# Expert stage pipelined: search for the top eight moved ahead, halves summed by VectorE, dense tiles in the gaps of the normalisation, choice in 16 bits

## What was changed

- The search is split. Its first part (`find`: maxima and indices of a score tile) is done two chunks ahead, between the sums of the expert outputs at a chunk's end, for chunks 2 and 3 of the four; chunk 1's is done ahead of the loop. The score products go to other PSUM banks.
- VectorE adds the halves of a scattered bank (`total`), one straight from PSUM; ScalarE copies only the other half. Between these sums VectorE builds the cells in four blocks instead of eight and takes their maxima. GpSimd keeps the multiplication.
- The choice of cell numbers (`select`) is done in 16-bit numbers, with no part on GpSimd.
- Of the eight dense tiles, the fourth, the fifth and the last three stand at new places in TensorE's order, and ScalarE does all eight Gelus ahead of the sigmoids of the gates, where five came after the root.
- TensorE no longer waits for the last sum of a chunk before it starts the next.

`cells`, `best` and `places` are the old loops of the search, split.

```diff
-        gbank = flat + [hps[1][:]]
+        trflat = trps[:].rearrange("p a b t -> p (a b t)")
+        gbank = flat + [trflat]
+        simb = [trflat, hps[0][:], hps[1][:], trflat]
         hbank = [(hps[0][:], hps[1][:]), (flat[0], flat[1])]
         ybank = [yps[:], sim[1][:].rearrange("p (n d) -> p n d", d=D)]
-        GI = 3
+        GI, GA, GB = 3, 2, 4
...
                 def products(j):
-                    def total(k):
-
-                        pool.wait_ge(ev_ok, SB * j + k + 1)
-                        if k >= 2:
-                            pool.wait_ge(p_ok, SB * j + k - 1)
-                        nc.gpsimd.tensor_tensor(sm[:, k % 2], ev[:, k % 2, 0], ev[:, k % 2, 1], ALU.add).then_inc(sum_ok, 1)
-
-                    total(0)
                     for k in range(SB):
...
-                        if k + 1 < SB:
-                            total(k + 1)
                         pool.wait_ge(sum_ok, SB * j + k + 1)
                         g = gg[:, :, 2 * a:2 * a + 2, q * SLOTS:(q + 1) * SLOTS].rearrange("r c b t -> r b c t")
-                        nc.gpsimd.tensor_tensor(g, sm[:, k % 2], g, ALU.mult).then_inc(p_ok, 1)
-
-                positions(0)
...
-                    positions(j + 1)
...
-                        nc.scalar.activation(ev[:, k % 2].rearrange("r w b c s -> r (w b c s)"), flat[k % 2], ACT.Copy).then_inc(ev_ok, 1)
+                        nc.scalar.activation(ev[:, k % 2], sps[k % 2][:, 0], ACT.Copy).then_inc(ev_ok, 1)
...
+                def chunk(j, n, n2):
+                    if n2 is not None:
+                        act.wait_ge(sim_ok, TG * n2)
+                        normed(n2)
                     evictions(j)
...
                         act.wait_ge(o_mm, j + 1)
-                        dense(n, 0, GI)
+                        dense(n, 0, GA)
                     act.wait_ge(x2_mm, j + 1)
                     nc.scalar.activation(x2T[:], sim[0][:], ACT.Copy).then_inc(x2T_ok, 1)
+                    if n is not None:
+                        dense(n, GA, GB)
                     act.wait_ge(xh_mm, j + 1)
                     nc.scalar.activation(xh, hps[0][:], ACT.Copy, scale=coef[:, 0:1]).then_inc(xh_ok, 1)
+                    if n is not None:
+                        dense(n, GB, CC)
                     for k, (gate, bank) in enumerate(((gx, hps[1][:]), (ga, yps[:].rearrange("p n d -> p (n d)")))):
                         act.wait_ge(gate_mm, 2 * j + k + 1)
                         nc.scalar.activation(gate, bank, ACT.Sigmoid, bias=bg[:, k:k + 1]).then_inc(gate_ok, 1)
...
-                    if n is not None:
-                        dense(n, GI, CC)
                     hidden(j, 0, EARLY)
...
+                def find(n, g):
+                    dve.wait_ge(sim_ok, TG * n + g + 1)
+                    hold(2 * g)
+                    for p in range(2):
+                        for h in range(H):
+                            rows = simb[g][:, (p * H + h) * NK:(p * H + h + 1) * NK]
+                            last = nc.vector.max(s8[p][:, g * H + h], rows)
+                    last.then_inc(find_ok, 1)
+                    dve.wait_ge(find_ok, TG * n + g + 1)
+                    hold(2 * g + 1)
+                    for p in range(2):
+                        for h in range(H):
+                            rows = simb[g][:, (p * H + h) * NK:(p * H + h + 1) * NK]
+                            last = nc.vector.max_index(i8[p][:, g * H + h], s8[p][:, g * H + h], rows)
+                    last.then_inc(top_ok, 1)
...
+                def numbers(n, link):
                     dve.wait_ge(top_ok, TG * n + TG)
                     nc.vector.tensor_scalar(f8[0], i8[0][:], float(NK), None, ALU.mult)
                     link(nc.vector.tensor_copy(f8[1], i8[1][:]))
-                    after()
...
+                def cells(x, link, after):
+                    i, m_, w = CELL_BLOCKS[x]
+                    lo = sum(b[1] * b[2] for b in CELL_BLOCKS[:x])
+                    if x == 0:
+                        after()
+                    for dst, src in ((cand, s8), (ecell, f8)):
+                        block = [P, HG, m_, w]
+                        last = nc.vector.tensor_tensor(dst[:, :, lo:lo + m_ * w].rearrange("p r (i c) -> p r i c", c=w),
+                                                       src[0][:, :, i:i + m_, None].to_broadcast(block),
+                                                       src[1][:, :, None, 0:w].to_broadcast(block), ALU.add)
+                    if x == len(CELL_BLOCKS) - 1:
+                        link(last)
...
+                def best(x, link, after):
+                    if x == 0:
+                        after()
+                        hold(2 * TG)
+                    for r in range(H * x, H * x + H):
                         last = nc.vector.max(sc8[:, r], cand[:, r])
-                    link(last)
-                    after()
-                    hold()
+                    if x == TG - 1:
+                        link(last)
+                def places(link, after):
+                    after()
+                    hold(2 * TG + 1)
                     for r in range(HG):
                         last = nc.vector.max_index(pk[:, r], sc8[:, r], cand[:, r])
                     link(last)
-                    after()
-                    nc.vector.tensor_copy(pkf, pk[:]).then_inc(pkf_ok, 1)
+                def choose(n, link, after):
+                    after()
+                    nc.vector.tensor_copy(pos, pk[:].rearrange("p r k -> p (r k)")[:, :, None].to_broadcast([P, HG * TOPK, 2]))
                     link(nc.vector.tensor_copy(zr[:], sc8[:, :, 0]))
                     after()
                     nc.vector.tensor_tensor(wsm[:], sc8[:], zr[:, :, None].to_broadcast([P, HG, TOPK]), ALU.subtract).then_inc(sc_ok, 1)
+                def total(j, k):
+                    dve.wait_ge(ev_ok, SB * j + k + 1)
+                    if k >= NSM:
+                        dve.wait_ge(p_ok, SB * j + k - NSM + 1)
+                    nc.vector.tensor_tensor(sm[:, k % NSM], sps[k % 2][:, 1], ev[:, k % 2], ALU.add).then_inc(sum_ok, 1)
+                def totals_and_cells(j, n, made):
+                    link, after = links(n, step_ok, PER, made)
+                    for k in range(SB):
+                        total(j, k)
+                        if k == 1:
+                            numbers(n, link)
+                        elif 2 <= k < 2 + len(CELL_BLOCKS):
+                            cells(k - 2, link, after)
+                        elif 2 + len(CELL_BLOCKS) <= k < 2 + len(CELL_BLOCKS) + TG:
+                            best(k - 2 - len(CELL_BLOCKS), link, after)
+                    places(link, after)
+                    choose(n, link, after)
...
+                        at = slice(g * H * TOPK, (g + 1) * H * TOPK)
+                        wide_ = [P, H * TOPK, NCELL // 2, 2]
+                        last = nc.vector.tensor_tensor(eq[:, at].rearrange("p r (c x) -> p r c x", x=2), pos[:, at, None, :].to_broadcast(wide_),
+                                                       iota_r[:, 0:NCELL].rearrange("p (c x) -> p c x", x=2)[:, None].to_broadcast(wide_),
+                                                       ALU.is_equal)
+                    link(last)
+                    after()
+                    for g in range(TG):
+                        found = eq[:, g * H * TOPK:(g + 1) * H * TOPK].rearrange("p (h k) c -> p h k c", k=TOPK)
+                        cells = ecell[:, g * H:(g + 1) * H, None, :].to_broadcast([P, H, TOPK, NCELL])
+                        last = nc.vector.tensor_tensor(found, found, cells, ALU.mult)
+                    link(last)
+                    after()
+                    link(nc.vector.tensor_tensor(eq[:, :, 0:NCELL // 2], eq[:, :, 0:NCELL // 2], eq[:, :, NCELL // 2:NCELL], ALU.add))
+                    after()
+                    nc.vector.tensor_reduce(esel, eq[:, :, 0:NCELL // 2], AX.X, ALU.add).then_inc(eqr_ok, 1)
...
-                    add_up(j)
+                    add_up(j, 0)
+                    add_up(j, 1)
+                    if n2 is not None:
+                        find(n2, 0)
+                        find(n2, 1)
+                        find(n2, 2)
+                    add_up(j, 2)
+                    if n2 is not None:
+                        find(n2, 3)
+                    add_up(j, 3)
+                    finish(j)
...
+                for g in range(TG):
+                    find(1, g)
+                with dve.Fori(0, STEPS - 2) as j:
+                    chunk(j, j + 1, j + 2)
+                chunk(STEPS - 2, STEPS - 1, None)
+                chunk(STEPS - 1, None, None)
...
+                def scatter(j):
                     pe.wait_ge(hot_ok, j + 1)
                     for k in range(SB):
                         a, q = k // BANKS, k % BANKS
                         if k >= 2:
-                            pe.wait_ge(ev_ok, SB * j + k - 1)
```

(122 more changed lines are left out.)

90 lines of the change are left out of this document (29 added, 61 removed).

## What the kernel has to compute

```python
# memory layer of layer 0: 8 heads, 32 x 32 keys, top 8
q = (xn @ w_q.T).reshape(b, n, 2, h, kd).transpose(2, 0, 1, 3, 4)
sim = jnp.einsum('pbnhd,hkpd->pbnhk', q, keys)
s, i = jax.lax.top_k(sim, k)
all_scores = (s[0][..., :, None] + s[1][..., None, :]).reshape(b, n, h, k * k)
all_idx = (i[0][..., :, None] * nk + i[1][..., None, :]).reshape(b, n, h, k * k)
scores, pk = jax.lax.top_k(all_scores, k)
idx = jnp.take_along_axis(all_idx, pk, axis=-1)
o = jnp.einsum('bnd,bnhkd->bnhk', inputs, key_in[idx])
o = jax.nn.gelu(o, approximate=False) * jax.nn.softmax(scores, axis=-1)
out0 = jnp.einsum('bnhk,bnhkd->bnd', o, key_out[idx])
...
# layer 1: recurrence h = ai * h + sqrt(1 - ai_sq) * xi, then
h = jax.nn.silu(jnp.einsum('td,edh->teh', xf, w1)) * jnp.einsum('td,edh->teh', xf, w3)
out1 = jnp.einsum('te,ted->td', cw, jnp.einsum('teh,ehd->ted', h, w2))
```

## Baseline

| | |
|---|---|
| median of three runs | 1163.68 us (1163.17 to 1168.18) |
| profiled execution, its own time | 1162.9 us |
| its span in the profile | 1161.1 us |
| PE (TensorE) busy | 872.7 us, 75% |
| DVE (VectorE) busy | 875.1 us, 75% |
| ACT (ScalarE) busy | 645.3 us, 56% |
| POOL (GpSimd) busy | 582.9 us, 50% |
| granted TensorE clock, mean | 0.876 |

### Profiler output for the unedited kernel

The page is one execution under the profiler, slowest core; times in us unless marked ns, Lnnn a source line. Parts: engine busy times, 40 slices in busy tenths (PEclk is TensorE's granted clock), DMA queues, the critical chain, the costliest instruction groups (busy, mean ns, idle before and its releaser), DMA issues.

```text
span 1161.1 us, 14839 instructions
## 1 busy us (share of the span) xinstructions
PE 872.7 (75%) x4736; PEld 511.3 (44%) x4736; DVE 875.1 (75%) x2288; ACT 645.3 (56%) x1122; POOL 582.9 (50%) x379
## 2 busy tenths in 40 slices
PE   3767549889888898746113699958898588975998
PEld 2323234444444444443003446645366444665465
DVE  5676368999999999555999989589894998911201
ACT  4367779999999999442212273333633246322532
POOL 0011138999999999500205435473453736534233
PEclk9878859999999999976657789977999779996799
DMA  2151143143342512016000000000000000000000
GB/s 80 38 147 75 75 127 91 55 110 109 79 128 58 133 40 56 1 53 237 1 0 2 1 0 1 1 20 0 0 0 20 1 0 0 0 20 1 1 1 10
DMA packets 21995, 51.42 MB, mean 44 GB/s; under 512 B 3902, under 2 KB 10977, under 8 KB 21545
## 3 DMA queue, kind: packets, MB, share of 16 engines
q1 hardware_dynamic: 21929, 50.66, 14.9%
HBM read 39.90 MB, written 10.75 MB: 44 GB/s over the span
## 4 chain that ended last, share of the span: by engine, by line
DVE 25%; PE 22%; issue 3%; ACT 3%; POOL 2%; DMA 0%; DVEq 0%; ACTq 0%; SPq 0%; POOLq 0%
DVE rone L1161 6%; PE hps L1376 4%; DVE i L1090 4%; PE sps L1376 3%; PE sim L1393 3%; PE yps L1393 3%; DVE cw L1172 2%; DVE s L1083 2%; DVE pk L1111 2%; DVE ecell L1099 1%; PE sps L1334 1%; DVE cand L1099 1%; DVE cw L1133 1%; POOL sm L931 1%; POOL gg L940 1%
## 5 line engine op out<-in xcount | busy, mean ns | idle before, releaser
L625 POOL TENSOR_TENSOR hc<-hst,cb 128x1024 f32<-128x1024 f32 x128 | 299.9, 2372 | 52.1 <-DVE hst L587 50.8
L587 DVE TENSOR_TENSOR_SCAN hst<-dA,dbx 128x1024 f32<-128x1024 f32 x128 | 286.2, 2274 | 9.1 <-issue 5.6
L922 POOL TENSOR_TENSOR hid<-hid,h 128x512 f32<-128x512 f32 x88 | 134.9, 1542 | 151.4 <-ACT h L993 151.4
L558 ACT ACTIVATE prod<-uT,BT 128x256 f32<-128x256 f32 x442 | 188.3, 494 | 4.1 <-PE dbx L507 3.6
L507 PEld LDWEIGHTS dbx<-ident,prod 128*128 128x128 f32 x1024 | 112.5, 143 | 147.8 <-DVE hst L587 90.8
L507 PE MATMUL dbx<-ident,prod 128*128 128x128 f32 x1024 | 142.1, 283 | 41.3 <-DVE hst L587 27.3
L569 ACT ACTIVATE dA<-dtr,Au 128x1024 f32<-128x1024 f32 x128 | 145.3, 1136 | 1.4 <-DVE hst L587 1.3
L531 PE MATMUL yps<-hc,red 128*64 128x512 f32 x512 | 137.7, 617 | 3.4 <-POOL hc L625 3.4
L969 ACT ACTIVATE ev<-sps 128x512 f32<-128x512 f32 x64 | 37.8, 597 | 123.0 <-PE sps L1356 86.0
L1161 DVE TENSOR_TENSOR rone<-ecell,iota_r 128x2048 f16<-128x2048 f16 x64 | 98.7, 1618 | 0.0
L931 POOL TENSOR_TENSOR sm<-ev 128x256 f32<-128x256 f32 x64 | 46.7, 731 | 100.2 <-ACT ev L969 92.4
(11 more groups left out here) (236 smaller groups left out, 1570.7 us busy)
## 6 DMA issues: line engine op xcount, KB each, us to landing
cb<-scr_c SPq DMA_DIRECT2D x64, 256.0 KB, 4.0
dtr<-scr_dt SPq DMA_DIRECT2D x32, 256.0 KB, 5.8
scr_xc<-xc SPq DMA_DIRECT2D x8, 512.0 KB, 3.1
scr_dt<-dt_t SPq DMA_DIRECT2D x8, 512.0 KB, 4.4
xch<-scr_xc SPq DMA_DIRECT2D x8, 512.0 KB, 4.9
w<-w_dram SPq DMA_DIRECT2D x1, 2816.0 KB
w<-w_dram SPq DMA_DIRECT2D x1, 1408.0 KB
scr_x<-x SPq DMA_DIRECT2D x2, 512.0 KB, 3.2
```

Of the source, the lines that this page charges most:

```text
L558: ins = nc.scalar.activation(out, u_, ACT.Copy, scale=b_)
L587: nc.vector.tensor_tensor_scan(hst[:, k % NH], dA[:, k % NA], dbx[k % 2][:], 0.0, ALU.mult, ALU.add).then_inc(scan_ok, 1)
L625: nc.gpsimd.tensor_tensor(hc[:, k % NHC], hst[:, k % NH], cb[:, g % NC_], ALU.mult).then_inc(hc_ok, 1)
L922: nc.gpsimd.tensor_tensor(h, h, h3[:, i % 2], ALU.mult).then_inc(hid_ok, 1)
```

## Forecast, written ahead of the run

The expert stage's four chunks of about 139 us were taken to wait in turn for VectorE and TensorE; -10 - 10 - 10.5 + 11 + 9 = -10.5, rounded to -10, gave 1154 us, range 1138 to 1170.

## Timing with the edit

Run time went down by 4.5%.

The changed kernel takes 1113.6 us (median of four runs, 1111.18 to 1116.04) against 1165.9 us for the kernel before beside it: ratio 0.955, 95% interval 0.952 to 0.959, about 52 us less.

What follows compares the result with a forecast made beforehand.

Steps and rivals of the forecast that it cites:

- Sums on VectorE: Last chunk's scatter: about 1.0 us a bank instead of 1.54, -9 over 16 banks, -1 without the last store's wait.
- the 1.6 us that the forecast feared: Scatter: totals queue behind contended cell sums, 1.6 us a bank instead of 1.25, +17; with Gelu +6, 1177 us; slower 0.20.
- the three passages: Expert sums to next layer's output: about -5 on each of two passages (52 us instead of 57), last chunk -10.
- Finds at the end of the chunk: Chunk's end: search moves behind the previous chunk's expert sums, where VectorE waited for TensorE; sums and finds 22 us.
- Normalisation: ScalarE's sigmoids, square and root behind the last Gelu, two table loads ahead of first Silu: +3 in three chunks, +9.
- Prologue: Choice in 16 bits 11.5 us instead of 18, GpSimd's tiles no longer holding VectorE up (-4): -10.5.
- First chunk: Chunk 1's find stands bare before the first scatter: 18 + 31 us where 38 stood, +11.

## Afterwards

### Why the forecast fell short

The forecast was 1154 us, 10 us less than before; the kernel came to 1113.6, about 52 us less than the 1165.9 measured beside it. The direction was right, and so was the place of the largest gain; the cost that was given to the new order in the normalisation came out as a gain, and other terms were sized too small or too large.

**The main cause.** Most of the gain lies between the first expert sum of a chunk and the next output of the memory layer: 58.9, 58.2 and 52.7 us before, 50.2, 47.4 and 38.1 after. It comes from taking the sum of the two halves away from GpSimd, together with taking the finds off the start of the chunk. The changed kernel with the sums back on GpSimd (and TensorE again waiting for a chunk's last sum) took 1158.2 us, 44.6 more; with only the finds of the last two chunks at the start of the chunk again it took 1146.6, 33.0 more. The two add up to more than the whole 52, because each works only with the other: with the sums on GpSimd the first two passages took 60.6 and 59.8 us, with the finds in front 67.5 and 63.9, so neither half alone made them shorter than the 58.9 and 58.2 before. GpSimd's sum and product set 1.54 us for each of 16 banks however free VectorE is, and VectorE can't sum while it searches for 18 us. The four blocks of cells in place of eight, and TensorE's dropped wait, were not tried alone.

**Sums on VectorE: right mechanism, sized too small.** The estimate was 1.0 us a bank without cell work and 20 us for a scatter with it. Measured are 0.8 us a bank (TensorE 0.66 us, then ScalarE's copy and a sum of 0.42 us, two banks in turn) and 16.0 us from the first sum to the last. A bank beside cell sums took 1.29 us, so the 1.6 us that the forecast feared did not come about. The mixing product behind it was left at 10 us and took 7.4: the granted clock was 0.73 to 0.83 in it before (8.9 to 10.0 us) and 1.00 after. What gives it the full clock is shown only in part. With the sums back on GpSimd the four took 37.6 us instead of 29.6 and none had the full clock. But it was 32.9 us with only the old order of the dense tiles put back, 32.8 with the finds in front, and 38.5 in the kernel before with the scatter's waits filled, although the scatter then had a clock of 0.99. So the sums on VectorE are needed for it in these runs and are not enough. In sum the three passages were forecast at -20 and gave -34.1.

**Finds at the end of the chunk: right.** 22 us were counted for the expert sums with the finds between them; measured is 22.8, where the sums alone took 16.3. Putting them back at the start cost 17.3 and 16.5 us a passage, more than the 11.5 that was then expected, as the end shortened by only 1.9 and 3.6 us and the mixing product lost 1.6. Why the end did not shorten fully was not tried.

**Normalisation: the step with the wrong sign.** It said that Gelus ahead of the sigmoids put two table loads and four activations in front of the first hidden tile, +3 us in each of three chunks. Measured are -2.0, -3.3 and -3.6; this one step is 18 of the 41 us missed. The cost itself is real. From the end of the last Gelu to the first hidden tile's activation it is 2.1 us in every stage with the old order and 6.6 in every stage with the new one. And the kernel before with only the new order took 1175.2 us, 0.9% more, with stages of 33.0, 37.5 and 39.2 us; the second, at nearly the same clock as before (0.73 against 0.72), is 3.0 us longer, the forecast's own figure. What the step left out is TensorE's clock: it left the products ahead of the last Gelu as long as they were at a partly halved rate. In the kernel before the granted clock was 0.72 in the first 18 us of the normalisation and the last Gelu ended 24.2 to 25.7 us behind the layer's output; in the changed kernel the clock was 1.00 and it ended at 17.9. With the new order in the kernel before it ended in the second chunk at 24.2, at a clock of 0.72, where it had ended at 25.4 at 0.73: so the order alone gives about 1 us ahead of the last Gelu, and the clock about 6. The pair of products with the first projection took 2.07 us before, at a granted clock of 0.50, and 1.12 now, at 1.00:

```profile
802.10 2.07 PE L1412 MATMUL hps<-x2T,wx 128*128 128x512 f32 x2 [1.76 <-ACT x2T L1008]
```

```profile
780.61 1.12 PE L1466 MATMUL hps<-x2T,wx 128*128 128x512 f32 x2
```

The first line is the kernel before, the second the kernel after: a wait of 1.76 us for ScalarE's copy stood ahead of the one, and a dense tile ran there ahead of the other. By the Trainium skill, page "TensorE: Matmul & The Clock Gate", section "What's actually happening", the array runs at 1.2 or at 2.4 GHz by how busy it was; the two durations agree with that.

Neither half of the change keeps this clock alone. With the old dense order in the changed kernel the clock fell to 0.63 behind the wait and the stages took 33.3, 34.4 and 34.5 us; with the new order in the kernel before it was 0.91, 0.73 and 0.66 in the three chunks. Filling the scatter's waits in the kernel before raised the scatter's clock to 0.99, but it fell to 0.61 in the normalisation and the time stayed the same (ratio 0.9997). Filling only the wait for the copy, with the old order, kept the clock in the first chunk (stage 30.1 us) and not in the next two (36.4 and 34.6). With the sums on GpSimd and the new order it was 1.00 in the second and third chunk, although the scatter was slow, and 0.76 in the first (35.9 us); with the finds in front it was 1.00 in all three. So in these runs a stage held 1.00 only with the new order, and came near it once with the old one (0.97, the wait filled); what part of the change supplies the rest is open. These two and the changed kernel have, unlike the kernel before with the new order, a select that ends earlier and no VectorE search that ends with the mixing product; neither was tried alone.

**Prologue: right, a little too small.** -10.5 was forecast and -13.2 measured, 0.7 of it ahead of the stage. The choice takes 10.5 instead of 18.0 us, and the two small VectorE instructions beside GpSimd's position tiles took 2.59 and 2.30 us before and 0.42 and 0.15 now.

**First chunk: right way, too large.** +11 was forecast, for 18 us of bare finds, and +4.2 measured, again because scatter and mixing product take 24 us instead of the 31 assumed.

**Not forecast.** The one-hot stage became 5.3 us shorter in three chunks with unchanged code; its last product took 8.1 to 10.3 us instead of 10.3 to 11.4. In the prologue, where GpSimd is idle, the same product takes 4.9 us in both kernels; whether fewer of its instructions now fall beside GpSimd's was not tried. The last stretch became 4.1 us longer. It was 88.9 to 89.0 us in every profiled kernel with the old dense order and 92.4 to 93.1 in every one with the new. The last chunk has no dense tiles; what the order moves there is the eight pairs of products with `wdx`, now ahead of the gates. At that point the clock is 0.55, and they stand in the way:

```profile
1022.69 1.80 PE sim L1469 x8
1024.49 0.63 PE sim L1476 x2
1025.12 0.72 PE sim L1477 x2
...
1029.46 0.72 PE sim L1477 x2
1030.18 2.00 PE hps L1480 x2
```

The gates start 5.7 us behind the logits here (1030.18 - 1024.49), where they followed at once before.

### What to carry to other kernels

Where a slow engine does two short steps for each item of a pipeline, move one of them to an engine that can read the source directly, and move that engine's own long work off the same stretch in the same change: undoing either one gives back most of the gain (44.6 and 33.0 of 52 us here). Before pricing an order of work on TensorE, read the granted clock of the stage; durations from a stage at half rate price the next kernel wrongly if its clock differs. The same reordering was worth 6.4 us in one kernel and cost 0.9% in the other.

### What the runs showed of the hardware

- A sum that reads one operand from PSUM and one from SBUF took VectorE 0.40 to 0.43 us (26.4 us for 64), the same for the 45 that ran beside a GpSimd instruction and the 19 that did not. Of the cell sums with both operands in SBUF, those of 128x128 that started under a GpSimd instruction took 0.83 us, against 0.28 in the prologue where GpSimd is idle. The Trainium skill, page "SBUF — State Buffer", section "SBUF: two separate sides", says that VectorE with two SBUF inputs and GpSimd take a shared pair of ports in turn, for a whole instruction; both numbers agree.
- In the second and third chunk of the changed kernel the clock was 0.65 and 0.69 in the scatter and 1.00 in the whole mixing product behind it; in the last chunk it held 1.00 through scatter and mixing product and fell to 0.55 in a normalisation without dense tiles.
